# Another order of a channel's step on all five engines of a fused attention and convolution kernel

## The edit

Each engine's list of a step is replaced; the pieces are the same. A step on TensorE now begins with Q's and K's projections of channel n between the scores of heads 4 and 5 of channel n - 1, and the scores of heads 0 to 3 of channel n stand at its end. The convolutions of a channel stretch over steps n - 2 and n - 3. In SyncE's list stacks 0 to 2 of a channel follow each other, and stack 3 begins the next step. GpSimd's split of XT is cut in two pieces, with one of the Toeplitz tile between them. `over_channels` takes the numbers of steps at either end that stay outside the loop.

```diff
@@ -167,14 +167,18 @@
             return not isinstance(channel, int) or 0 <= channel < N
-        def over_channels(eng, step):
-            for n in range(3):
+        def begins(channel, first):
+            return exists(channel) and not (isinstance(channel, int) and channel < first)
+        def over_channels(eng, step, ahead, behind):
+            for n in range(-ahead, behind + 1):
                 step(n)
-            with eng.Fori(3, N - 2) as n:
+            with eng.Fori(behind + 1, N - ahead) as n:
                 step(n)
-            for n in range(N - 2, N + 2):
+            for n in range(N - ahead, N + behind):
                 step(n)
         def wait(eng, s, value):
@@ -309,44 +313,50 @@
             for layer in range(LAYERS):
                 load_toeplitz(sp, 0, layer)
+            def next_xt(n):
+                sp.wait_ge(xts_ready, 2 * n)
+                load_xt(n)
+            def next_toeplitz(m, layer):
+                sp.wait_ge(c_done, 6 * (m - 1) + (2 * layer + 2))
+                load_toeplitz(sp, m, layer)
+            def next_x(n):
+                sp.wait_ge(res_done, n)
+                load_x(n)
+            def next_stack(n, c):
+                stack(sp, n, c)
+            def store(m):
+                if not exists(m):
+                    return
+                sp.wait_ge(x_ready, 3 * m + 3)
+                sp.dma_start(out[bass.ds(m, 1), :, :].rearrange("a (b p) d -> p (a b) d", p=P),
+                             OUT[:, :, :]).then_inc(out_stored, 16)
             def step(n):
-                def next_toeplitz(layer):
-                    if exists(n - 2) and exists(n - 1):
-                        sp.wait_ge(c_done, 6 * (n - 2) + (2 * layer + 2))
-                        load_toeplitz(sp, n - 1, layer)
-                def next_stack(c):
-                    if exists(n) and exists(n + 1):
-                        stack(sp, n + 1, c)
-                def next_xt():
-                    if exists(n) and exists(n + 2):
-                        sp.wait_ge(xts_ready, 2 * n + 4)
-                        load_xt(n + 2)
-                def next_x():
-                    if exists(n - 1) and exists(n):
-                        sp.wait_ge(res_done, n)
-                        load_x(n)
-                def store():
-                    if exists(n - 2):
-                        sp.wait_ge(x_ready, 3 * (n - 2) + 3)
-                        sp.dma_start(out[bass.ds(n - 2, 1), :, :].rearrange("a (b p) d -> p (a b) d", p=P),
-                                     OUT[:, :, :]).then_inc(out_stored, 16)
-                next_xt()
-                next_toeplitz(0)
-                next_stack(0)
-                next_toeplitz(1)
-                next_stack(1)
-                next_x()
-                store()
-                next_stack(2)
-                next_stack(3)
-                next_toeplitz(2)
-            over_channels(sp, step)
+                if begins(n - 1, 1):
+                    next_stack(n - 1, 3)
+                if begins(n - 2, 1):
+                    next_x(n - 2)
+                if begins(n + 1, 2):
+                    next_xt(n + 1)
+                if begins(n - 3, 1):
+                    next_toeplitz(n - 3, 2)
+                if begins(n - 2, 1):
+                    next_toeplitz(n - 2, 0)
+                store(n - 4)
+                if begins(n, 1):
+                    next_stack(n, 0)
+                if begins(n, 1):
+                    next_stack(n, 1)
+                if begins(n - 2, 1):
+                    next_toeplitz(n - 2, 1)
+                if begins(n, 1):
+                    next_stack(n, 2)
+            over_channels(sp, step, 1, 4)
             sp.wait_ge(out_stored, 16 * N)
@@ -480,9 +490,9 @@
                         wait(pe, u_low, 3 * m)
                     else:
                         pe.wait_ge(x_ready, 3 * m + layer)
-                    if layer < 2:
-                        last_q = 2 * m + 6 + 2 * layer
+                    if layer == 1:
+                        last_q = 2 * m + 8
                         pe.wait_ge(q_ready, min(last_q, 2 * N) if isinstance(m, int) else last_q)
                     toeplitz_product(C_bank[0], X if layer else X1, TP[:, layer, 0, :], c_done)
                 else:
@@ -500,39 +510,39 @@
             pe.wait_ge(pb_copied, 2 * (L // PAIR_ROWS))
             def step(n):
-                early = isinstance(n, int) and n == 0
+                if begins(n, 2):
+                    next_q(n)
+                scores(n - 1, 4)
+                if begins(n, 1):
+                    next_k(n)
+                transposes(n - 1, 0)
+                scores(n - 1, 5)
+                conv(n - 3, 1, 0)
+                transposes(n - 1, 1)
+                scores(n - 1, 6)
+                project_out(n - 2)
+                transposes(n - 1, 2)
+                conv(n - 3, 1, 1)
+                if begins(n, 1):
+                    values(n)
+                scores(n - 1, 7)
+                transposes(n - 1, 3)
+                transposes(n - 1, 4)
+                conv(n - 3, 2, 0)
+                attend(n - 1, 0)
+                transposes(n - 1, 5)
+                transposes(n - 1, 6)
+                conv(n - 3, 2, 1)
+                transposes(n - 1, 7)
                 scores(n, 0)
-                if not early:
-                    values(n)
-                transposes(n - 1, 6)
+                conv(n - 2, 0, 0)
                 scores(n, 1)
-                transposes(n - 1, 7)
-                conv(n - 2, 0, 0)
+                attend(n - 1, 1)
                 scores(n, 2)
-                attend(n - 1, 1)
                 scores(n, 3)
-                if not early:
-                    next_q(n + 1)
                 conv(n - 2, 0, 1)
-                scores(n, 4)
-                transposes(n, 0)
-                scores(n, 5)
-                transposes(n, 1)
-                conv(n - 2, 1, 0)
-                next_k(n + 1)
-                scores(n, 6)
-                transposes(n, 2)
-                conv(n - 2, 1, 1)
-                scores(n, 7)
-                transposes(n, 3)
-                project_out(n - 1)
-                conv(n - 2, 2, 0)
-                transposes(n, 4)
-                attend(n, 0)
-                transposes(n, 5)
-                conv(n - 2, 2, 1)
-            over_channels(pe, step)
+            over_channels(pe, step, 0, 3)
         @block.scalar
@@ -631,32 +641,32 @@
                 nc.scalar.copy(U[:, :], C_bank[0][:, L:2 * L]).then_inc(u_ready, 1)
             def step(n):
-                copy_pt(n - 1, 6)
-                copy_u(n - 2, 0)
-                exps(n, 0)
-                exps(n, 1)
-                exps(n, 2)
-                copy_ao(n - 1, 1)
-                if exists(n + 1):
-                    copy_q(n + 1)
-                copy_v(n)
-                exps(n, 3)
-                copy_pt(n, 0)
-                copy_u(n - 2, 1)
-                exps(n, 4)
-                if exists(n + 1):
-                    copy_k(n + 1)
-                copy_pt(n, 2)
-                exps(n, 5)
-                exps(n, 6)
-                copy_pt(n, 3)
-                copy_u(n - 2, 2)
-                copy_pt(n, 4)
-                exps(n, 7)
-                copy_ao(n, 0)
-                copy_pt(n, 5)
-            over_channels(act, step)
+                copy_ao(n - 2, 0)
+                copy_pt(n - 2, 5)
+                copy_pt(n - 2, 6)
+                copy_u(n - 3, 0)
+                exps(n - 1, 0)
+                exps(n - 1, 1)
+                copy_v(n - 1)
+                exps(n - 1, 2)
+                copy_ao(n - 2, 1)
+                if begins(n, 1):
+                    copy_q(n)
+                exps(n - 1, 3)
+                if begins(n, 1):
+                    copy_k(n)
+                copy_pt(n - 1, 0)
+                copy_u(n - 3, 1)
+                exps(n - 1, 4)
+                exps(n - 1, 5)
+                copy_pt(n - 1, 2)
+                exps(n - 1, 6)
+                copy_pt(n - 1, 3)
+                copy_pt(n - 1, 4)
+                exps(n - 1, 7)
+                copy_u(n - 3, 2)
+            over_channels(act, step, 0, 3)
         @block.vector
@@ -824,42 +834,46 @@
                                                    ALU.mult, ALU.add).then_inc(x1_ready, 1)
             def step(n):
-                attention_low(n - 1, 0)
-                maxima(n, 0)
-                copy_pt(n - 1, 7)
-                maxima(n, 1)
-                image_low(n - 2, 0)
-                inverse(n, 0)
-                maxima(n, 2)
-                inverse(n, 1)
-                maxima(n, 3)
-                image(n - 2, 0)
-                split_high(n + 1, 0, q_ready)
-                inverse(n, 2)
-                maxima(n, 4)
-                attention_low(n - 1, 1)
-                copy_pt(n, 1)
-                inverse(n, 3)
-                image_low(n - 2, 1)
-                maxima(n, 5)
```

(86 more changed lines are left out.)

## What the kernel has to compute

```python
q = (msa @ Wq + bq).reshape(B, N, L, H, Hd)   # k, v alike; N = 64, L = 256, H = 8, Hd = 32
scores = jnp.einsum('bnihd,bnjhd->bnhij', q, k) / jnp.sqrt(jnp.float32(Hd))
scores = scores + jnp.transpose(pair @ Wpb + bpb, (0, 3, 1, 2))[:, None]
attn = jax.nn.softmax(scores, axis=-1)
attn_out = jnp.einsum('bnhij,bnjhd->bnihd', attn, v).reshape(B, N, L, D)
x = msa + (attn_out @ Wo + bo)
x = (x - mu) * jax.lax.rsqrt(var + EPS) * gamma + beta
for each of 3 layers:                          # k = outer product of the filters hx, hy
    y = jnp.fft.irfft2(rfft2(x) * k_f)[..., :L, :L]
    x = y + x * bias[:, None, None]
```

## The kernel as it stood

| what | value |
|---|---|
| time, median of 3 (lowest to highest) | 1621.39 us (1620.99 to 1627.68) |
| profiled execution: its own time, span | 1615.15 us, 1613.4 us |
| mean granted clock of TensorE | 0.974 |
| busy PE, PEld, DVE, ACT, POOL, share of the span | 89%, 77%, 73%, 64%, 65% |
| chain that ended last: DMA, SPq (issues on SyncE's queue), DVE, PE | 30%, 27%, 15%, 14% |
| STACK DMAs: count, median time from issue to landing | 1016, 4.1 us |

### One profiled run, no edit

The page is one execution under the profiler, slowest core; times in us unless marked ns, Lnnn a source line. Parts: engine busy times, 40 slices in busy tenths (PEclk is TensorE's granted clock), DMA queues, the critical chain, the costliest instruction groups (busy, mean ns, idle before and its releaser), DMA issues.

```text
span 1613.4 us, 46210 instructions
## 1 busy us (share of the span) xinstructions
PE 1432.4 (89%) x11952; PEld 1244.2 (77%) x11952; DVE 1182.7 (73%) x4129; ACT 1024.7 (64%) x3303; POOL 1049.4 (65%) x1733
## 2 busy tenths in 40 slices
PE   4645899999999998999999999999999999999986
PEld 1204788888888888888888888888888888888875
DVE  4204787778777887778777887778777887778774
ACT  1216667666666667666766667666766667666762
POOL 0003777677766776677777776677767777677763
PEclk8857999999999999999999999999999999999999
DMA  9797667776678777877777777877788777877773
GB/s 366 297 351 158 147 142 161 170 168 159 146 164 182 159 146 155 178 160 151 159 168 171 160 150 161 176 163 151 158 167 172 160 150 161 176 162 148 159 158 59
DMA packets 187239, 276.14 MB, mean 171 GB/s; under 512 B 24144, under 2 KB 126416, under 8 KB 185168
## 3 DMA queue, kind: packets, MB, share of 16 engines
q1 hardware_dynamic: 184672, 272.13, 74.4%
q10 hardware_dynamic: 2544, 3.74, 0.8%
HBM read 122.09 MB, written 19.46 MB: 88 GB/s over the span
## 4 chain that ended last, share of the span: by engine, by line
DMA 30%; SPq 27%; DVE 15%; PE 14%; issue 11%; DVEq 1%; ACT 1%; ACTq 0%; POOL 0%; POOLq 0%
DMA STACK<-QKS 25%; SPq L238 24%; DMA pair_sb<-in_pairT 5%; DVE QKS L719 5%; PE S_bank L402 3%; DVE PR L759 2%; SPq L245 2%; PE C_bank L206 2%; DVE QKS L712 2%; DVE PT L774 2%; PE T_bank L426 1%; PE C_bank L196 1%; DVE neg_max L759 1%; PE C_bank L227 1%; PE A_bank L227 1%
## 5 line engine op out<-in xcount | busy, mean ns | idle before, releaser
L903 POOL TENSOR_SCALAR PR<-PR,inv_sum 128x256 f32<-128x256 f32 x1024 | 545.1, 544 | 445.7 <-DVE inv_sum L768 443.2
L602 ACT ACTIVATE PR<-PR,neg_max 128x256 f32<-128x256 f32 x1024 | 513.3, 514 | 7.1 <-DVE neg_max L759 6.8
L759 DVE CUSTOM_DVE_ANT_0 PR<-S_bank,PB 128x256 f32<-128x256 f32 x1024 | 386.3, 417 | 115.3 <-DMA PB<-pb_dram 65.2
L616 ACT COPY PT<-T_bank 128x512 f32<-128x512 f32 x384 | 227.6, 593 | 168.9 <-PE T_bank L426 168.8
L402 PE MATMUL S_bank<-STACK 128*128 128x256 f32 x1024 | 236.6, 313 | 99.3 <-DMA STACK<-QKS 88.3
L426 PE MATMUL T_bank<-ident_sb,PR 128*128 128x128 f32 x2048 | 312.0, 275 | 5.2 <-POOL PR L903 5.2
L402 PEld LDWEIGHTS S_bank<-STACK 128*128 128x128 f32 x1024 | 156.0, 191 | 151.5 <-issue 105.2
L206 PE MATMUL C_bank<-TYS,US 128*128 128x256 f32 x1152 | 264.1, 318 | 3.7 <-ACT U L631 3.7
L426 PEld LDWEIGHTS T_bank<-ident_sb,PR 128*128 128x128 f32 x2048 | 234.4, 140 | 33.3 <-POOL PR L903 30.5
L196 PE MATMUL C_bank<-TP,X 128*128 128x256 f32 x768 | 232.9, 385 | 5.0 <-issue 4.1
L630 ACT CAST US<-C_bank 128x256 fp32r<-128x256 f32 x192 | 71.6, 373 | 255.8 <-PE C_bank L198 255.8
(11 more groups left out here) (64 smaller groups left out, 2381.6 us busy)
## 6 DMA issues: line engine op xcount, KB each, us to landing
STACK<-QKS SPq DMA_DIRECT2D x1016, 128.0 KB, 4.1
TP<-filters_dram SPq DMA_DIRECT2D x192, 256.0 KB, 4.9
pair_sb<-in_pairT SPq DMA_DIRECT2D x16, 2048.0 KB, 10.1
XT<-in_xT SPq DMA_DIRECT2D x64, 256.0 KB, 5.1
XR<-in_x SPq DMA_DIRECT2D x64, 256.0 KB, 4.6
out<-OUT SPq DMA_DIRECT2D x64, 256.0 KB, 4.6
pb_dram<-pb_stage ACTq DMA_DIRECT2D x64, 32.0 KB
W<-in_w SPq DMA_DIRECT2D x4, 256.0 KB, 12.7
```

The lines of the kernel that those rows point to most:

```text
L602: nc.scalar.activation(PR[:, h, b, :], PR[:, h, b, :], ACT.Exp, bias=neg_max[:, h, b:b + 1], scale=-1.0, accum_out=row_sum[:, h, b:b + 1]) ...
L616: nc.scalar.copy(PT[:, h, :, :], T_bank[h % 2][:, :]).then_inc((pt_even, pt_odd)[h % 2], 1)
L759: nc.vector.tensor_tensor_reduce(out=PR[:, h, b, :], in0=S_bank[h % 2][:, b * L:(b + 1) * L], in1=PB[:, h, b, :], scale=-1.0, scalar=3.0e3 ...
L903: nc.gpsimd.tensor_scalar(PR[:, h, b, :], PR[:, h, b, :], inv_sum[:, h, b:b + 1], 1.0, ALU.mult, ALU.mult).then_inc(norm_done, 1)
```

## Forecast, written ahead of the run

The prediction took TensorE to bound the loop over channels, with 1.38 us idle a step removed and a new wait of 0.45 us added: 1621 - 62 x (1.38 - 0.45) = 1563 us, range 1538 to 1597.

## Measured

Faster: a run takes 8.8% less time than it did.

| | before | changed |
|---|---|---|
| time, median (lowest to highest) | 1624.54 us (1620.99 to 1633.18) | 1482.38 us (1480.6 to 1484.51) |
| span of the profiled execution | 1613.4 us | 1482.7 us |
| step, mean of 50 in the middle (from output projection to output projection) | 22.72 us | 20.72 us |
| busy PE, DVE, ACT, POOL, share of the span | 89%, 73%, 64%, 65% | 94%, 80%, 70%, 72% |

The ratio is 0.912 (0.908 to 0.916): the kernel is 142 us faster, and the spans of the two profiled executions differ by 130.7 us. The change was worth far more than forecast.

The account below looks back on a forecast made before the run.

Parts of the forecast that it names:

- The sign: Whole kernel: the change makes it faster, chance 0.83; within 0.5% 0.07; slower 0.10.
- the place: Loop over channels: TensorE's idle 1.38 us a step stands before a channel's first scores, waiting for the first stack.
- What bounds the loop: TensorE.: Loop over channels: TensorE is busy 563.49 of 600 us, leaving 1.38 us idle a step of 22.6 us.
- Where the stacks would stand.: New step: K's split ends about 6.3 us in, first stack lands by 13.5, first scores at about 16.5.
- A floor of 1536 us: Loop over channels: at most the whole idle 1.38 us a step goes, 85 us over about 62 steps.
- A new wait of 0.45 us a step before the transposes of a channel's last head: Last head, scores to transposes: chain of 5.2 to 5.7 us against 5.1 us of other TensorE work; 0.45 taken.
- Fill and drain unchanged.: Before and after the loop: fill and drain stay three steps deep, so no time changes there.

## Review

### Why the prediction was wrong

The forecast was faster, 1563 us with 1538 to 1597 as range. The sign and the place were right, the time was 80 us too high, and the "floor" of 1536 us that it named was no floor.

**The main cause.** What set the 22.7 us step before were two closed ways of one length, and both go through VectorE's split of K and SyncE's one-by-one issues, about 0.64 us apart. One goes through QKS, the tile of the split Q and K, which has one buffer: last stack of a channel landed, split of the next channel's Q, 6.7 us of VectorE's list to the end of K's split, 12.2 us to the last stack's last issue, 3.6 us to its landing. The other goes through TensorE: scores of head 2, the first product of a convolution, ScalarE's copy of its result U, VectorE's list to K's split, nine issues, landing of the stack of heads 2 and 3, scores of head 2 of the next channel. With TensorE's wait for the stacks alone taken out of the old kernel the time stayed (1617.5 us, ratio 0.999); with VectorE's wait at QKS alone taken out it stayed too (1622.9 us, ratio 1.001); with both out it fell to 1515.7 us, ratio 0.935. So opening both ways is worth 106 of the 142 us with the old order of all lists. The new order shortens both: 3.0 us from the start of Q's split to the end of K's, and stacks that land 3.6 us or more before their scores. TensorE then sets the step, 20.72 us every time.

**What bounds the loop: TensorE.** Half wrong. The old step was put as TensorE's work plus an idle 1.38 us before the first scores of a channel, where it waited for the first stack. TensorE did wait, though for the second stack, ahead of head 2, but taking that wait away gave nothing. The sign came out right in spite of this, because the change cuts both ways.

**Where the stacks would stand.** This step was right. K's split was put 6.3 us into the new step and the landing of the first stack by 13.5; the split ends at 5.8 us and the stack lands by 12.4 us at the latest, with its scores at 16.0 (counted from Q's projection at 901.09 us).

**"A floor of 1536 us", from 1.38 us idle a step.** This is the step that failed most. It took the busy time of TensorE (21.36 us a step over 400 us in the middle) as its work, and so 1.38 us a step as the most that could go; about 2.0 us went. The work is 20.72 us: the 0.64 us between them were gaps that the modelled ends of the matmuls covered. In the old order with neither wait the shortest steps took 20.81 us, so at most about 0.1 us of the 0.64 is the order of the lists, and the rest was waiting. Over 60 steps the mis-sized term is 38 us.

**A new wait of 0.45 us a step before the transposes of a channel's last head, 28 us in all.** It did not come. The chain was sized well, 5.2 to 5.7 us forecast and 5.23 measured from the end of the last scores (911.39 us) to the end of the last normalisation (916.62); the work of TensorE meanwhile was put at 5.1 us and took 5.37, to 916.76. The transposes start 0.14 us after their data, so the margin is thin.

**Fill and drain unchanged.** Wrong by 11 us: 5.2 us sooner at the start, 6 us at the end. These three terms, 38, 28 and 11 us, make 77 of the 80 us; the rest is within the spread of the kernel before (1621 to 1633 us).

**The new order carried more than K's way.** With K's projection, copy and split alone moved up in the old kernel the time was 1563.0 us. That is 58 us of the 142; its steps were 21.79 us, though TensorE was shown busy 99% of the time. And the new order needs the early issue: with the stacks of the changed kernel held back to a later product the time was 1758.7 us. That delay closes a longer way of its own, so the run does not say what the order is worth with the stacks issued as late as before.

**What stays open.** Between the old order with neither wait (mean step 21.08 us) and the changed kernel (20.72 us) lie 0.36 us a step. In the former GpSimd waits 1.1 us a step for a Toeplitz tile, which the latter's order of SyncE's queue may have cured; that was not tried by itself. Nor was each of the two ways shortened alone by an order that computes the right result: that either holds the step was shown by taking the waits out. And that no wait is left in the changed kernel's step rests on its profile alone: with only K's way moved up the steps were just as even (21.78 to 21.79 us), and waits were left in them.

### What to carry to other kernels

A wait on the busiest engine is not yet the limit. Follow each tile with a single buffer round until it closes (who fills it, who empties it, what stands in the in-order lists between), and add up the trip; two trips of the same length hide each other, and an edit that opens only one gives nothing. The pieces that feed such a trip belong next to each other in a list, and the issues of its DMAs count as its time.

For the gain to be had, do not subtract TensorE's idle time from the step: the modelled busy time holds small waits. The busy share of the weight loads was the closer measure here.

### What the runs showed that was not expected

- Two waits, each removable at no change of the time (0.999 and 1.001) and worth 6.5% together.
- Putting the four DMA issues of one stack ahead of one Toeplitz load in SyncE's queue cost 2.4%. The load's reader, GpSimd, then waited 92.0 us of 900 instead of 0.6, and VectorE waited 106.7 us for the stacks instead of 18.4; which of them carries the loss is open.
- Moving a piece of 0.4 us in a list, away from a wait and behind another, cost 1.7%: it took 0.67 us in the new place, and the step grew by 0.64 us.
